# One set of small vector operations and one power product for both groups of a pair of LayerNorms

## The diff under test

`PairNorm` replaces the two `Norm` objects of a pair in the five stages with two lanes. Each lane's statistics go into one half of a shared tile of 128 x 8 x 6. The six small operations then run once over 128 x 8, behind the statistics of both lanes, and GpSimd makes one power and one offset product over 128 x 8. The passes that apply the norm stay as they were, one per tile, each lane with its own `applied` semaphore; both lanes wait for the one offset (or rstd). In the ffn's inner norm, VectorE now applies both lanes before it multiplies by the gain, where before it finished one lane and then the other. Rotary and self keep `Norm`.

```diff
-        self.half = self.sb("half", [P, TG])
+        self.half = self.sb("half", [P, 2 * TG])
...
+class PairNorm:
...
+    STEPS = 4
...
+        N = 2 * TG
+        self.core, self.eps, self.gain, self.shift, self.scalar = core, eps, gain, shift, scalar
+        self.stats, self.t = sb("stats", [P, N, 6]), sb("t", [P, 4, N])
+        self.center, self.var, self.rstd = sb("center", [P, N]), sb("var", [P, N]), sb("rstd", [P, N])
...
+    def at(self, j, t):
+        return slice(j * TG + t, j * TG + t + 1)
+
+    def statistics(self, dve, j, r):
+
+        for t in range(TG):
+            i = dve.bn_stats(self.stats[:, j * TG + t, :], r[:, t * D:(t + 1) * D])
+        i.then_inc(self.step, 1)
+
+    def moments(self, dve, G):
+
+        base = G * self.STEPS + 2
+        mean_e, sq_e, mean_o, sq_o = (self.stats[:, :, i] for i in (1, 2, 4, 5))
+        sq, diff, total, between = (self.t[:, i, :] for i in range(4))
+        dve.wait_ge(self.step, base)
+        dve.scalar_tensor_tensor(sq, sq_e, self.eps * D, sq_o, ALU.add, ALU.add)
+        dve.tensor_tensor(diff, mean_e, mean_o, ALU.subtract)
+        dve.tensor_tensor(total, mean_e, mean_o, ALU.add).then_inc(self.step, 1)
+        dve.wait_ge(self.step, base + 1)
+        dve.scalar_tensor_tensor(between, diff, 0.25, diff, ALU.mult, ALU.mult)
+        dve.tensor_scalar(self.center[:, :], total, -0.5 if self.scalar else 0.5, None, ALU.mult).then_inc(self.step, 1)
+        dve.wait_ge(self.step, base + 2)
+        dve.scalar_tensor_tensor(self.var[:, :], sq, 1.0 / D, between, ALU.mult, ALU.add).then_inc(self.var_ready, 1)
+
+    def on_gpsimd(self, pool, G):
+
+        pool.wait_ge(self.var_ready, G + 1)
+        pool.tensor_tensor(self.rstd[:, :], self.var[:, :], self.core.half[:, :], ALU.pow).then_inc(self.rstd_ready, 1)
+        if self.scalar:
+            pool.wait_ge(self.rstd_ready, G + 1)
+            pool.tensor_tensor(self.offset[:, :], self.center[:, :], self.rstd[:, :], ALU.mult).then_inc(self.offset_ready, 1)
+
+    def on_scalar(self, act, G, j, r, out):
+
+        act.wait_ge(self.offset_ready, G + 1)
         for t in range(TG):
...
+            i = act.activation(out[:, t, 0:D], r[:, t * D:(t + 1) * D], ACT.Identity, scale=self.rstd[:, self.at(j, t)],
+                               bias=self.offset[:, self.at(j, t)])
+        i.then_inc(self.applied[j], 1)
...
@@ cross_attention, strided and context: GpSimd, VectorE
-                        for j in range(2):
-                            norm[j].on_gpsimd(pool, 2 * last[0] + last[1], offset=True)
+                        norm.on_gpsimd(pool, 2 * last[0] + last[1])
...
                     for j in range(2):
                         dve.wait_ge(res_ready, 2 * G + j + 1)
-                        norm[j].on_vector_first(dve, G, res[j])
+                        norm.statistics(dve, j, res[j])
+                    norm.moments(dve, G)
...
@@ feed_forward: GpSimd, VectorE
                     send(0, 0)
                     if pair_exists(last[0]):
-                        for j in range(2):
-                            inner[j].on_gpsimd(pool, 2 * last[0] + last[1])
+                        inner.on_gpsimd(pool, 2 * last[0] + last[1])
                     send(0, 1)
                     send(1, 0)
                     if pair_exists(last[0]):
-                        for j in range(2):
-                            outer[j].on_gpsimd(pool, 2 * last[0] + last[1], offset=True)
+                        outer.on_gpsimd(pool, 2 * last[0] + last[1])
                     send(1, 1)
...
-                        inner[j].on_vector_first(dve, G, res[j])
-                    for j in range(2):
-                        inner[j].on_vector_second(dve, G, res[j], res[j][:, :])
-                    for j in range(2):
-                        dve.wait_ge(inner[j].step, inner[j].steps * (G + 1))
+                        inner.statistics(dve, j, res[j])
+                    inner.moments(dve, G)
+                    for j in range(2):
+                        inner.on_vector(dve, G, j, res[j], tiled(res[j][:, :]))
+                    for j in range(2):
+                        inner.gain_and_shift(dve, G, j, res[j], res[j][:, :])
+                    for j in range(2):
+                        dve.wait_ge(inner.shifted[j], G + 1)
...
@@ recurrence, VectorE (mixed; norm in the same way)
                         dve.wait_ge(picks.used, g + 1)
-                        mixed[j].on_vector_first(dve, G, picks.sum[j])
+                        mixed.statistics(dve, j, picks.sum[j])
+                    mixed.moments(dve, G)
...
@@ last_norm: GpSimd
-                    for j in range(2):
-                        norm[j].on_gpsimd(pool, G, offset=True)
+                    norm.on_gpsimd(pool, G)
```

More of the change, by code:

```diff
@@ L67, in again, with tiled @@
     return not (isinstance(G, int) and G == 0)
+def tiled(x):
+    return x.rearrange("p (t d) -> p t d", d=D)
 def is_zero(n):
@@ L166, with __init__ @@
 class Norm:
-    def __init__(self, core, name, stack, eps, gain=None, shift=None, scalar=False):
+    def __init__(self, core, name, stack, eps, gain=None, shift=None):
         self.core, self.eps, self.gain, self.shift = core, eps, gain, shift
@@ L178, in __init__ @@
         self.step = core.sem(name + "_step")
[L179 to L188, removed]
+        self.steps = 4 + (0 if gain is None else 2)
     def on_vector_first(self, dve, g, r):
@@ L204, in on_vector_first @@
         dve.scalar_tensor_tensor(between, diff, 0.25, diff, ALU.mult, ALU.mult)
[L205 to L208, removed]
+        dve.tensor_scalar(self.mean[:, :], total, 0.5, None, ALU.mult).then_inc(self.step, 1)
         dve.wait_ge(self.step, base + 3)
@@ L219, in on_vector_second @@
         i.then_inc(self.step, 1)
-        if self.gain is not None:
-            self.on_vector_third(dve, g, r, out)
-    def on_vector_third(self, dve, g, r, out):
+        if self.gain is None:
+            return
         base = g * self.steps + self.steps - 2
[L226 to L229, removed]
+        dve.wait_ge(self.step, base)
         tiles = r[:, :].rearrange("p (t d) -> p t d", d=D)
@@ L234, in on_vector_third @@
                           self.shift.unsqueeze(1).to_broadcast([P, TG, D]), ALU.add).then_inc(self.step, 1)
-    def on_scalar(self, act, g, r, out):
-        act.wait_ge(self.offset_ready, g + 1)
-        for t in range(TG):
[L240 to L246, removed]
-        for t in range(TG):
-            i = act.activation(out[:, t, 0:D], r[:, t * D:(t + 1) * D], ACT.Identity, scale=self.rstd[:, t:t + 1],
-                               bias=self.offset[:, t:t + 1])
-        i.then_inc(self.applied, 1)
@@ L252, in on_gpsimd @@
[L252 to L258, removed]
+    def on_gpsimd(self, pool, g):
+        pool.wait_ge(self.var_ready, g + 1)
+        pool.tensor_tensor(self.rstd[:, :], self.var[:, :], self.core.half[:, 0:TG], ALU.pow).then_inc(self.rstd_ready, 1)
@@ new lines, with __init__, on_vector, gain_and_shift @@
+class PairNorm:
+    STEPS = 4
+    def __init__(self, core, name, stack, eps, gain=None, shift=None, scalar=True):
+        sb = lambda nm, shape: core.sb(f"{name}_{nm}", shape, stack=stack)
+        N = 2 * TG
+        self.core, self.eps, self.gain, self.shift, self.scalar = core, eps, gain, shift, scalar
+        self.stats, self.t = sb("stats", [P, N, 6]), sb("t", [P, 4, N])
+        self.center, self.var, self.rstd = sb("center", [P, N]), sb("var", [P, N]), sb("rstd", [P, N])
+        self.step, self.var_ready, self.rstd_ready = (core.sem(f"{name}_{n}") for n in ("step", "var_ready", "rstd_ready"))
+        self.applied = [core.sem(f"{name}_applied{j}") for j in range(2)]
+        if scalar:
+            self.offset, self.offset_ready = sb("offset", [P, N]), core.sem(name + "_offset_ready")
+        if gain is not None:
+            self.gained, self.shifted = ([core.sem(f"{name}_{n}{j}") for j in range(2)] for n in ("gained", "shifted"))
+    def at(self, j, t):
+        return slice(j * TG + t, j * TG + t + 1)
+    def statistics(self, dve, j, r):
+        for t in range(TG):
+            i = dve.bn_stats(self.stats[:, j * TG + t, :], r[:, t * D:(t + 1) * D])
[4 more added lines that the diff above has]
+        sq, diff, total, between = (self.t[:, i, :] for i in range(4))
+        dve.wait_ge(self.step, base)
+        dve.scalar_tensor_tensor(sq, sq_e, self.eps * D, sq_o, ALU.add, ALU.add)
[14 more added lines that the diff above has]
+        act.wait_ge(self.offset_ready, G + 1)
+        for t in range(TG):
+            i = act.activation(out[:, t, 0:D], r[:, t * D:(t + 1) * D], ACT.Identity, scale=self.rstd[:, self.at(j, t)],
+                               bias=self.offset[:, self.at(j, t)])
+        i.then_inc(self.applied[j], 1)
+    def on_vector(self, dve, G, j, r, out):
+        dve.wait_ge(self.rstd_ready, G + 1)
+        for t in range(TG):
```

(82 more changed lines are left out.)

## The program it belongs to

```python
def _layernorm(x):
    return (x - mean(x)) / sqrt(var(x) + 1e-5)   # over the last axis

x = _layernorm(x + attention(x))                  # rotary
x = _layernorm(x + decoder_layer(x, ctx))         # self, strided, ffn: each ends in g*(x-m)/sqrt(v+1e-6)+b
x = _layernorm(x + gated_experts(x))              # 8 experts, 2 per token
x = _layernorm(x + recurrence(x))
x = _layernorm(x + cross_attention(x, ctx))       # context
x = _layernorm(x + capped_experts(x))             # 8 experts of at most 512 rows
```

## The kernel as it stood

| | |
|---|---|
| Time, median of 3 | 2405.33 us (2404.32 to 2409.39) |
| Profiled execution, its time | 2405.36 us |
| Its span | 2403.5 us |
| Busy share: TensorE, VectorE, ScalarE, GpSimd | 78%, 54%, 42%, 26% |
| GpSimd powers in the five stages with two lanes | 16 in each of 7 norms, about 1.0 us each |
| VectorE busy, slices of 60 us from 780 to 960 us (strided) | 7, 9 and 6 tenths |
| VectorE busy, slices of 60 us from 1742 to 1863 us (recurrence) | 9 and 8 tenths |

### Its profile

How to read it: one execution, slowest core, us unless ns; L and a number is a source line. 1 busy time by engine, 2 the same in 40 slices (tenths; PEclk the granted TensorE clock), 3 DMA queues, 4 the chain that set the end, 5 groups by cost and what they waited for, 6 DMA issues and landing times. The chain is left out here.

```text
span 2403.5 us, 46002 instructions
## 1 busy us (share of the span) xinstructions
PE 1876.5 (78%) x15488; PEld 1406.1 (59%) x15488; DVE 1288.7 (54%) x4297; ACT 1016.7 (42%) x1767; POOL 629.0 (26%) x708
## 2 busy tenths in 40 slices
PE   6999996999997896867716999999466488872930
PEld 3767674677775675555515999999233355541620
DVE  4666665566665796455533333333698434441137
ACT  2555553555554353434411222222577355441213
POOL 0000000000000011266651333333122135555632
PEclk9999998999999897877757999999678788886975
DMA  3111110211110210111115666665210233201235
GB/s 129 41 31 35 37 28 27 58 37 43 44 39 25 69 63 24 50 50 40 44 33 157 192 189 193 190 190 152 77 53 18 78 89 88 79 19 29 67 93 153
DMA packets 157283, 183.42 MB, mean 76 GB/s; under 512 B 59898, under 2 KB 90214, under 8 KB 156923
## 3 DMA queue, kind: packets, MB, share of 16 engines
q1 hardware_dynamic: 140028, 157.79, 22.2%
q0 software_dynamic: 14848, 20.13, 2.6%
q10 hardware_dynamic: 2304, 4.20, 0.5%
HBM read 112.62 MB, written 37.90 MB: 63 GB/s over the span
## 5 line engine op out<-in xcount | busy, mean ns | idle before, releaser
L1936 POOL DMA_INDIRECT first_out<-gated_y,gated_xs x144 | 140.1, 973 | 281.9 <-DVE gated_y L2040 257.7
L2029 DVE TENSOR_TENSOR gated_hT<-psum,gated_gate 128x512 f32<-128x512 f32 x144 | 99.6, 692 | 210.4 <-PE psum L1972 210.4
L1560 POOL DMA_INDIRECT first_in<-first_rows,first_index x128 | 129.3, 1011 | 104.0 <-DVE first_index L1548 64.3
L1560 POOL DMA_INDIRECT second_in<-second_ticket,second_index x128 | 125.2, 978 | 104.3 <-DVE second_index L1548 64.1
L1972 PE MATMUL psum<-gated_xT,gated_wg 128*128 128x256 f32 x576 | 149.0, 381 | 1.5 <-DMA gated_wu<-in_e_wu 1.5
L1972 PE MATMUL psum<-gated_xT,gated_wu 128*128 128x256 f32 x576 | 148.7, 381 | 0.0
L1984 PEld LDWEIGHTS psum<-gated_wd,gated_hT 128*128 128x128 f32 x1152 | 139.9, 192 | 4.9 <-DVE gated_hT L2029 1.3
L1984 PE MATMUL psum<-gated_wd,gated_hT 128*128 128x128 f32 x1152 | 140.3, 275 | 0.9 <-DVE gated_hT L2029 0.9
L2014 ACT ACTIVATE gated_gate<-psum 128x512 f32<-128x512 f32 x144 | 86.0, 597 | 123.8 <-PE psum L1972 123.8
L1972 PEld LDWEIGHTS psum<-gated_xT,gated_wu 128*128 128x128 f32 x576 | 110.0, 191 | 15.1
L255 POOL TENSOR_TENSOR rotary_norm_rstd<-rotary_norm_var,half 128x4 f32<-128x4 f32 x16 | 16.2, 1011 | 386.4 <-DVE rotary_norm_var L210 386.4
(11 more groups left out here) (415 smaller groups left out, 4651.7 us busy)
## 6 DMA issues: line engine op xcount, KB each, us to landing
gated_wg<-in_e_wg SPq DMA_DIRECT2D x72, 256.0 KB, 3.0
gated_wu<-in_e_wu SPq DMA_DIRECT2D x72, 256.0 KB, 3.5
gated_wd<-in_e_wd SPq DMA_DIRECT2D x72, 256.0 KB, 3.0
gated_xs<-first_in SPq DMA_DIRECT2D x72, 129.0 KB, 2.4
recurrence_picks_rows<-first_out SPq DMA_DIRECT2D x16, 512.0 KB, 3.8
returned<-context_zeros SPq DMA_DIRECT2D x16, 512.0 KB, 5.5
last_rows<-returned SPq DMA_DIRECT2D x16, 512.0 KB, 4.2
strided_cT<-in_ctx_last SPq DMA_DIRECT2D x16, 320.0 KB, 3.3
```

What stands on the lines that cost most here:

```text
L1560: pool.indirect_dma_start(array, bass.IndirectOffsetOnAxis(ap=self.index[q][j][:, k, t:t + 1].bitcast(U32), axis=0), what, None, **bounds) ...
L1936: pool.indirect_dma_start(returned, bass.IndirectOffsetOnAxis(ap=xs[u][:, t, D:DW].bitcast(U32), axis=0), y[u % 2][:, t, :], None, bounds_ ...
L2029: dve.tensor_tensor(hT[u % 2][:, 2 * m:2 * m + 2, :].rearrange("p k q -> p (k q)"), up_bank(m), gate[m][:, :], ALU.mult).then_inc(h_ready, 1)
```

## Timing with the edit

Slower: a run takes 1.6% more time than it did.

The changed kernel takes 2443.99 us (median of 4, 2440.88 to 2447.1) beside 2406.6 us before (median of 4): a ratio of 1.0158, 95% interval 1.0144 to 1.0172, so about 1.6% slower. The trace says where. The rows are strided, feed-forward, recurrence, context and last.

A forecast was written before the change was run, and what follows sets the result against it. VectorE was taken to bound the last stage and nearly fill strided and recurrence, GpSimd's queue the feed-forward; in context ScalarE waits. +21, +5, +12, -5 and -9 sum to +24 us, less some 5 slack: 2424 us, range 2402 to 2434.

The forecast's parts named there:

- the right sign: Whole kernel: predicted slower, chance 0.70, against 0.18 for the same and 0.12 for faster.
- The last stage: Last stage: power, offset and ScalarE's passes come into the open once per pair, about 2.8 us a pair, +21 us.
- The power over 128x8: GpSimd's power: about 1.8 us if the excess goes by elements, held likelier; 1.0 us if it is fixed.
- The feed-forward stage: Feed-forward, GpSimd's queue: one power gains 0.2 us but brings the outer offset 0.8 us later, +5 us in eight pairs.
- The context stage: Context stage: ScalarE waits for lane 0's offset, which comes 1.6 us later, +12 us before slack.
- slack: Context stage: slack there should take some 5 us off the summed loss.
- The credits for strided and recurrence: VectorE nearly full there: one and two sets of 0.74 us less a pair give about -5 and -9 us.

## Afterwards

### Why the prediction had the right sign and the wrong size

The main cause of the measured 37 us: sharing one product holds each lane until both have statistics. In the last and the context stage the chain behind the statistics (power, offset, ScalarE's passes) ran beside VectorE's work on the other lane, and now it is waited for. With each lane's own norm put back in these two stages alone, the kernel took 2405.37 us, 0.9998 of the time before (0.9988 to 1.0008). That takes back the hold and the longer power of the shared product at once. With the power alone cut in two, lane 0's first, and the hold kept, the kernel took 2430.57 us: 13.4 of the 37 us, so the larger part is the hold.

- **The last stage, forecast at +21 us, lost 19.7 us.** The mechanism named, that VectorE may not overwrite lane 0's total while ScalarE has yet to read it, is what the trace shows: a wait of 3.83 us in each pair, 26.9 us in all, less what VectorE saves. With two sets of totals by turns the wait went, a pair fell from 11.77 to 7.90 us, and the kernel took 2413.97 us.
- **The power over 128x8, estimated at 1.8 us if the excess over a product goes by elements, takes 1.64 us** (1.01 us over 128x4). Doubling the columns adds 0.63 us, so by these two sizes some 0.38 us are fixed and 0.16 us go to each column. The Trainium skill's page "GPSIMD Engine Reference" (2.1, Instruction dispatch) describes a dispatch per instruction and then a loop over the elements; the two durations agree with such a shape. The length of the power is the smaller part of the loss, 0.63 of the 1.43 us by which a pair's passes in the context stage came later.
- **The feed-forward stage, forecast at +5 us, lost 3.6 us.** The step named, that the outer offset comes later by the longer power, is borne out: with the power cut in two the stage took 306.0 us in place of 308.9 us, beside 305.3 us before the change.
- **The context stage, forecast at +12 us of which slack should take 5, lost 16.0 us. This is one step that failed.** The passes start 1.43 us later in each pair, 11.4 us in eight, as the forecast's 12 us had it, but no slack took 5 us of it. And in the profiled execution TensorE ran more of the matmuls behind these passes at the lower clock. Windows after, from ScalarE's first pass to its first copy of the router's sums, of two neighbouring pairs (start:end, length, busy time and instructions of TensorE, its weight load, VectorE, ScalarE and GpSimd, granted clock, DMA share, GB/s):

```profile
2035.19:2049.06 13.87, 10.84 (x70) 4.60 (x68) 3.56 (x10) 11.23 (x23) 10.26 (x11) 1.00 0.47 152
...
2070.82:2086.34 15.52, 12.83 (x76) 5.57 (x76) 3.56 (x10) 11.22 (x22) 11.60 (x12) 0.89 0.50 136
```

  The same stretch of the program takes 13.87 us at a granted clock of 1.00 (2.4 GHz) and 15.52 us where part of it ran at 1.2 GHz (0.89 on average). Before, 2 of the 8 pairs took over 15 us here, after the change 5, and with the lanes' own norms put back in this stage none. Over the eight pairs the stretch grew by 6.4 us (114.0 to 120.4 us), and the stretch from there to the next pair's second residual (the sum that the norm takes, one for each lane) shrank by 1.8 us (113.3 to 111.5 us): with the later passes that makes the 16.0 us. The second part is not a firm size: in two executions with the same code in this stage, whose edits lay in the last one, the stage took 333.1 and 335.6 us, so it lost 10.0 and 12.5 us, and the two stretches together brought from -1.2 to 4.5 us. The Trainium skill's page "TensorE: Matmul & The Clock Gate" (Part 1) says that the clock is halved when the array idles; the traces agree, with 0.50 in the last stage, which has no matmul. That the later passes are what lowers the clock here was not tried by itself.
- **The credits for strided and recurrence, forecast at -5 and -9 us, came to -0.7 and -1.6 us. This is the larger step that failed.** VectorE does have less work there (138.68 to 133.01 us and 160.23 to 148.97 us), but a nearly full VectorE was taken as enough for most of the saving. It was busy for 75% and 81% of the two stages before. In the strided stage the pairs gain 3.6 us (first residual to last: 130.0 to 126.4 us). Its end (last residual to the next stage's load, 13.6 to 15.0 us) loses 1.4 us to the longer chain: there ScalarE's first pass starts 5.12 us behind the last residual, where it started 3.72 us behind it. Its start (first load to first residual, 42.0 to 43.5 us) loses 1.5 us before the stage has run a norm, so not to the chain; 0.6 us of that is a load that landed later, and whether the change causes it is not shown. In the recurrence a steady pair gains 0.80 us (21.37 to 20.57 us) of the 1.5 us that VectorE was spared. Of its 16 residuals 12 now end a wait for ScalarE's passes (15.0 us in all), where 3 did (9.6 us). A steady pair before and one after (start us, us, engine, line, operation, and in brackets the idle time before it and what ended it):

```profile
1779.54 0.69 DVE L2280 TENSOR_TENSOR recurrence_res<-psum,X 128x512 f32<-128x512 f32 x1 [0.16 <-issue]
...
1780.39 0.69 DVE L2280 TENSOR_TENSOR recurrence_res<-psum,X 128x512 f32<-128x512 f32 x1 [0.16 <-issue]
```

```profile
1785.14 0.69 DVE L2321 TENSOR_TENSOR recurrence_res<-psum,X 128x512 f32<-128x512 f32 x1 [0.34 <-ACT X L283]
...
1786.66 0.69 DVE L2321 TENSOR_TENSOR recurrence_res<-psum,X 128x512 f32<-128x512 f32 x1 [0.83 <-ACT X L283]
```

  From the first pair's first residual to the last pair's first its eight pairs gain 4.8 us, and its two ends give 3.1 us back.

So the context stage was sized some 9 us short and the two credits 12 us too high, while the last and the feed-forward stage were sized 3 us too high together: 18 of the 20 us between the forecast of 2424 us and the 2444 us measured.

### What to carry to other kernels

Two lanes with buffers of their own are a pipeline: merging their small operations saves instructions and makes the first lane wait for the second, so count the chain behind the merge and ask what ran beside it. If the consumer's buffers come free late, a second set can take that wait away: here the last stage took 82.7 us before, 102.4 us with the merge and 76.7 us with the merge and two sets. Two sets without the merge were not run, so how the gain divides between them is not shown. When a full engine is spared work, look for the next engine in the loop, and for the ends of the stage, where a longer latency is paid in full (1.4 us at the end of the strided stage), before the whole saving is credited.

### What the runs showed of the hardware

GpSimd's power to -0.5 took 1.01 us over 128x4 and 1.64 us over 128x8, so one instruction of twice the columns is 0.38 us cheaper than two; in the second norm of the recurrence the same 128x8 averaged 1.99 us, for a reason left open. VectorE's small operations took 0.16 us over 128x4 and 0.17 us over 128x8. The context stage, with the same code in three of the kernels, took 333.1, 335.6 and 339.1 us, with 3, 4 and 5 of its eight pairs taking over 15 us from ScalarE's first pass to its first copy of the router's sums, in place of some 13.9 us at full clock.
